# Graph attention with Strassen products: the order of the q blocks and the x of group 3 in the first unit

### What does this kernel compute?

```python
output = einsum('bni,io->bno', x, weight)      # x: 128 x 128 x 512, float32
q = einsum('bni,io->bno', x, wq)
k = einsum('bni,io->bno', x, wk)
alpha = einsum('bno,bmo->bnm', q, k)
alpha = maximum(alpha, 0) * (adj != 0)
alpha = softmax(alpha, axis=1)
y = layernorm(x + einsum('bnm,bmo->bno', alpha, output))
```

### Which lines change?

In unit 1 alone, GpSimd takes the last rstd of the unit before and the four q blocks of `j` = 0 ahead of the first two t sums of group 3, and two blocks of `j` = 1 ahead of the last two. ScalarE takes the two halves of x of group 3 after the blocks 22 and 21 of `j` = 1, where they stood before and after the block 22 of `j` = 0, and the first half of t of group 3 after block 11 of `j` = 1. All other units keep their order.

```diff
@@ ScalarE
-                    if more and u > 1:
+                    early = more and u > 1
+                    if early:
                         split_x(2 * u + 1, 0)
                     normalise(before[-2])
                     split_c(u, 0, 22)
-                    if u == 1:
-                        split_x(2 * u + 1, 0)
-                    if more:
+                    if early:
                         split_x(2 * u + 1, 1)
                     split_c(u, 0, 21)
                     normalise(before[-1])
...
                     copy_p1(u, 1)
                     split_c(u, 0, 11)
                     split_c(u, 1, 22)
-                    if more:
+                    if early:
                         split_t(2 * u + 1, 0)
+                    if u == 1:
+                        split_x(2 * u + 1, 0)
                     split_c(u, 1, 21)
+                    if u == 1:
+                        split_x(2 * u + 1, 1)
                     split_c(u, 1, 12)
                     split_c(u, 1, 11)
+                    if u == 1:
+                        split_t(2 * u + 1, 0)
                     if more:
                         split_t(2 * u + 1, 1)
@@ GpSimd
                 inverse_deviation(before[-2])
-                if more:
+                if u == 1:
+
+                    inverse_deviation(before[-1])
+                    for which in BLOCKS:
+                        split_c(u, 0, which)
                     sum_t(g, 0)
                     sum_t(g, 1)
-                inverse_deviation(before[-1])
-                if more:
+                    split_c(u, 1, 22)
+                    split_c(u, 1, 21)
                     sum_t(g, 2)
                     sum_t(g, 3)
-                for which in BLOCKS:
-                    split_c(u, 0, which)
-                split_c(u, 1, 22)
-                split_c(u, 1, 21)
+                else:
...
```

More of the change, by code:

```diff
@@ L743, in _ @@
                 inverse_deviation(before[-2])
-                if more:
+                if u == 1:
+                    inverse_deviation(before[-1])
+                    for which in BLOCKS:
+                        split_c(u, 0, which)
                     sum_t(g, 0)
                     sum_t(g, 1)
-                inverse_deviation(before[-1])
-                if more:
+                    split_c(u, 1, 22)
+                    split_c(u, 1, 21)
                     sum_t(g, 2)
                     sum_t(g, 3)
-                for which in BLOCKS:
-                    split_c(u, 0, which)
-                split_c(u, 1, 22)
-                split_c(u, 1, 21)
+                else:
+                    if more:
+                        sum_t(g, 0)
+                        sum_t(g, 1)
+                    inverse_deviation(before[-1])
+                    if more:
+                        sum_t(g, 2)
+                        sum_t(g, 3)
+                    for which in BLOCKS:
+                        split_c(u, 0, which)
+                    split_c(u, 1, 22)
+                    split_c(u, 1, 21)
                 if more:
```

### What did one profiled run look like?

One profiled execution on the slowest core, in us unless ns is written; L12 is line 12 of the kernel. 1 busy time (PEld: TensorE's weight loads), 2 busy tenths in 40 slices (PEclk: granted clock), 3 DMA queues, 4 the chain that ended last, 5 costly groups with the idle time before them and its releaser, 6 DMA issues.

```text
span 874.2 us, 13887 instructions
## 1 busy us (share of the span) xinstructions
PE 863.0 (99%) x4900; PEld 786.8 (90%) x4900; DVE 607.1 (69%) x1591; ACT 496.2 (57%) x947; POOL 649.2 (74%) x480
## 2 busy tenths in 40 slices
PE   9999999999999999999999999999999999999996
PEld 6978999898998989989898998989989899998996
DVE  5866767767676776767668576776767667677676
ACT  5744655647465564655646465564655546566453
POOL 4979787788778787787878778787787887867531
PEclk9999999999999999999999999999999999999998
DMA  8241624426253361624426253361524516344141
GB/s 323 69 151 49 211 94 125 150 82 208 73 169 97 109 205 49 198 78 130 173 72 213 79 157 109 104 210 49 184 82 127 186 60 197 106 132 133 42 140 49
DMA packets 46869, 113.10 MB, mean 129 GB/s; under 512 B 5200, under 2 KB 5200, under 8 KB 42576
## 3 DMA queue, kind: packets, MB, share of 16 engines
q1 hardware_dynamic: 46800, 112.22, 39.5%
HBM read 78.64 MB, written 33.55 MB: 128 GB/s over the span
## 4 chain that ended last, share of the span: by engine, by line
PE 93%; POOL 5%; DMA 1%; ACT 1%; DVE 1%; issue 0%; POOLq 0%; SPq 0%
PE vs_psum L451 29%; PE vs_psum L467 20%; PE vs_psum L442 18%; PE q_psum L442 14%; PE out_psum L484 3%; PE out_psum L479 3%; PE out_psum L487 3%; POOL t_sum L693 1%; POOL t_lo L698 1%; POOL moving_lo L704 1%; POOL s_lo L709 1%; DMA xT_raw<-xT 1%; POOL x_lo L667 1%; PE q_psum L364 0%; PE out_psum L364 0%; PE out_psum L482 0%
## 5 line engine op out<-in xcount | busy, mean ns | idle before, releaser
L667 POOL TENSOR_TENSOR x_lo<-xT_raw,x_hi 128x1024 fp32r<-128x1024 f32 x61 | 145.8, 2401 | 83.0 <-ACT x_hi L528 62.2
L572 ACT ACTIVATE x_rows<-x_rows,shift,rstd 128x512 f32<-128x512 f32 x127 | 103.7, 817 | 129.2 <-DVE shift L886 129.2
L698 POOL TENSOR_TENSOR t_lo<-t_sum,t_hi 128x1024 fp32r<-128x1024 f32 x62 | 148.6, 2408 | 37.5 <-ACT t_hi L536 37.5
L451 PE MATMUL vs_psum<-moving_hi,x_hi 128*128 128x384 f32 x512 | 171.7, 335 | 0.0
L451 PE MATMUL vs_psum<-moving_lo,x_hi 128*128 128x384 f32 x512 | 171.5, 335 | 0.0
L451 PE MATMUL vs_psum<-moving_hi,x_lo 128*128 128x384 f32 x512 | 171.4, 335 | 0.0
L704 POOL TENSOR_TENSOR moving_lo<-tmp,moving_hi 128x512 fp32r<-128x512 f32 (+1 forms) x96 | 119.4, 1264 | 38.5 <-ACT moving_hi L549 38.5
L467 PE MATMUL vs_psum<-moving_hi,x_hi 128*128 128x256 f32 x512 | 143.8, 281 | 1.7 <-POOL moving_lo L704 1.7
L467 PE MATMUL vs_psum<-moving_hi,x_lo 128*128 128x256 f32 x512 | 144.4, 282 | 0.0
L467 PE MATMUL vs_psum<-moving_lo,x_hi 128*128 128x256 f32 x512 | 144.3, 282 | 0.0
L549 ACT ACTIVATE moving_hi<-tmp 128x512 fp32r<-128x512 f32 (+1 forms) x128 | 77.5, 609 | 73.1 <-DVE tmp L794 72.7
(11 more groups left out here) (120 smaller groups left out, 1988.2 us busy)
## 6 DMA issues: line engine op xcount, KB each, us to landing
xT_raw<-xT SPq DMA_DIRECT2D x32, 1024.0 KB, 5.3
x_rows<-rows SPq DMA_DIRECT2D x128, 256.0 KB, 3.7
y_rows<-x_rows SPq DMA_DIRECT2D x128, 256.0 KB, 2.9
adj<-adjT SPq DMA_DIRECT2D x32, 256.0 KB, 4.3
wqk_raw<-wqkT SPq DMA_DIRECT2D x4, 512.0 KB, 5.2
w_raw<-w SPq DMA_DIRECT2D x1, 1024.0 KB, 12.1
```

The costliest lines, as they stand in the source:

```text
L451: mm = nc.tensor.matmul(vs_psum[:, E % 2, V0:V0 + LEFT], data[:, slot, i, E % PACK, :], mov[:, i, 0:3, :], start=(n == 0), stop=(n == 3 * ...
L572: nc.scalar.activation(x_rows[:, E % RING, :], x_rows[:, E % RING, :], ACT.Identity, bias=shift[:, c:c + 1], scale=rstd[:, c:c + 1]).then_ ...
L667: nc.gpsimd.tensor_tensor(x_lo[:, g % 3, 2 * part:2 * part + 2, :, :], xT_raw[:, 2 * part:2 * part + 2, :, :], f32(x_hi[:, g % 3, 2 * part ...
L698: nc.gpsimd.tensor_tensor(t_part(t_lo, u, g, 2 * part), t_sum[:, 2 * part:2 * part + 2, :, :], f32(t_part(t_hi, u, g, 2 * part)), ALU.subt ...
```

### How fast was the old version?

| | |
|---|---|
| time, median of 3 runs | 877.16 us (876.15 to 877.74) |
| profiled execution: time | 876.3 us |
| profiled execution: span | 874.2 us |
| TensorE matmul busy | 863.0 us (99%) |
| GpSimd busy | 649.2 us (74%) |
| VectorE busy | 607.1 us (69%) |
| ScalarE busy | 496.2 us (57%) |
| mean granted TensorE clock | 0.997 |

### What happened to the run time?

Change in run time: -0.36%.

The changed kernel takes 873.5 us (873.13 to 873.82, 6 runs) where the kernel before took 877.14 us, measured beside it (876.15 to 878.02, 6 runs). The ratio is 0.9964, with a 95% interval from 0.9954 to 0.9974: 3.6 us faster. The profiled execution took 873.82 us with a span of 871.9 us, against 876.3 and 874.2 us before. So the two profiles differ by 2.3 to 2.5 us only, and the medians by 3.6. Where the rest may come from is asked in the last experiment.

The account below looks back on a forecast made before the run. TensorE, busy 99% of the span, was taken to bound the kernel. The chunk that VectorE splits was to begin 2.9 us sooner, all of it reaching the end: 877.16 - 2.9 = 874.3 us, range 873.2 to 875.8.

Parts of the forecast that it names:

- Both stops come from in-order engines behind one load: TensorE's stops in the first Strassen unit, worth about 3.6 us, both start from the late load of x of group 3.
- The rstd and four low parts should run inside GpSimd's idle 5.23 us: Unit 1, GpSimd: the last rstd and four low parts of q fit in its 5.23 us wait for x.
- The first stop should vanish: TensorE's 1.47 us wait for u2 of the second output half goes, as ScalarE's copy no longer waits for group 3.
- GpSimd's last low part should end near 64.7 us: GpSimd's last two low parts of q end near 64.7 us, before TensorE wants them at about 66.8.
- VectorE's two splits (its own low parts) were to take 2.8 us and end at 67.8, leaving TensorE 0.7 us of waiting: Second stop, unit 1: shrinks to about 0.7 us; splits 2.8 us, ending at 67.8, with GpSimd's t sums until about 67.3.
- 2.9 us in all, so 874.3 us: VectorE's chunk begins near 67.9 instead of 70.82, and all 2.9 us reach the end, as later units wait nowhere.
- The stops' term: The 2.9 us by which TensorE's chunk split by VectorE should begin sooner, near 67.9 instead of 70.82.
- No new wait that would turn it round: Slower case: t sums and late x delay VectorE's splits and group 3's low parts, about 878.5 us; chance of slower 0.04.

Follow-up runs that it names:

- the last experiment: The kernel before, unchanged, profiled twice more, one execution of each cluster of its times: 876.63 us and 878.52 us.

### Why was the prediction right, and which sizes in it were off?

**The main cause.** In the kernel before, GpSimd and ScalarE stood idle for the late load of x of group 3 (GpSimd for 5.23 us), with work of unit 1 that did not need x queued behind it. TensorE paid with two stops of 1.47 and 1.69 us in the first Strassen unit. The change puts that work ahead of the load's readers. The first stop went, the second shrank to 1.14 us, and the kernel went from 877.14 to 873.5 us. Against two profiles of the kernel before with the clock at 1.00 around the stops, a stretch of unit 2 starts 2.4 and 2.7 us earlier (at 120.37 and not at 122.74 or 123.11 us). This is the part that is shown. Against a profile in which the granted clock fell behind the stops it is 4.59 us (124.96), of which the fall cost 1.54. The median of before lies between these, and so does the gain of 3.6 us.

**Both stops come from in-order engines behind one load: right, and both halves of the change are needed.** With the last rstd alone moved ahead of GpSimd's t sums (its sums of blocks of x), the kernel took 877.65 us against 876.97 of the kernel before, since GpSimd still ended its sixth low part at 70.4 us and the second stop grew to 2.38 us. With ScalarE's part alone it took 876.27 us, which can't be told from the kernel before. With GpSimd's new order but x left ahead on ScalarE it took 875.83 us: GpSimd then waited 4.33 us for ScalarE, which waited 3.09 us for the load, and its profile was no shorter from unit 1 to unit 2 than that of the kernel before (78.65 us in both, 76.22 in the changed kernel).

**The rstd and four low parts should run inside GpSimd's idle 5.23 us: only in part.** The low parts could start only behind ScalarE's high part, at 53.95, and ended at 59.01 us, 2.4 us after that idle time had ended in the kernel before (56.63). The first t sum came 2.3 us later for it, but the sixth low part still ended where it was forecast.

**The first stop should vanish, GpSimd's last low part should end near 64.7 us: right.** There was no stop, and it ended at 64.9.

**VectorE's two splits (its own low parts) were to take 2.8 us and end at 67.8, leaving TensorE 0.7 us of waiting: too small.** They took 1.68 and 1.76 us, ended at 68.4, and the wait was 1.14 us. The forecast had GpSimd's t sums end at 67.3 and VectorE 0.5 us behind them. It did end 0.55 us behind, but the last t sum was itself stretched, from 1.29 to 1.73 us, and ended at 67.85. That the t sums are the cause is shown: with them moved behind the splits, these took 1.29 us, the stop went, and the kernel took 871.96 us. The Trainium skill's page "SBUF — State Buffer", section "Who interferes with whom", says that a VectorE instruction with two inputs in SBUF contends with a GpSimd instruction that reads SBUF. The trace agrees: both of these splits read SBUF twice, and the additions of VectorE that read one input from PSUM kept their 0.69 us beside a busy GpSimd.

**2.9 us in all, so 874.3 us: two misses that pull opposite ways.** The term of the stops was too large, the sum had no term for what comes behind them, and it is partly luck that 874.3 came within 0.8 us of the 873.5 measured. The stops' term: the chunk of VectorE's splits was to start 2.9 us sooner. It started 2.4 us sooner than in the profile that the forecast was read from (68.45 against 70.82), and unit 2 by the same 2.4; against a later profile with the clock at 1.00 it is 2.7. The missing term: that profile showed a clock of 1.00 around both stops, and was of the faster cluster of executions (876.3 us), while the 877.16 us it was subtracted from lies between the two clusters. Adding 1.54 us in about every second execution to 2.4 or 2.7 gives an estimate of 3.2 to 3.5 us. It takes the one profiled pair for all executions.

**No new wait that would turn it round: right.** The chain of waits of the changed kernel is TensorE for 98% of the span. With a load of 256 KB issued ahead of x, the changed kernel still took 873.68 us, and GpSimd's first reader of x waited for nothing.

Open: what decides whether the clock falls. It fell behind stops of 1.94 and 1.68 us in one execution, and did not behind 1.65 and 1.69 us in another, nor behind 2.07 and 1.65 us in a third, with ScalarE's part alone. Of the ten executions of that kernel only one (877.78 us, not the profiled one) was in the upper range. Nor was the landing of x moved far enough to price it by a time.

### What carries over to other kernels?

When an in-order engine idles for a load, look at what is queued behind the first reader of that load: work that doesn't need it belongs ahead, on every engine of the chain, as one that still waits hands the wait on. Two stops that end with the same late producer aren't two prices: shorten the producer's queue, not the first stop. Where the runs of a kernel fall into two clusters, profile one execution of each before subtracting anything from the median.

### What did the runs show of the hardware?

- TensorE's granted clock can fall behind a single stop. Behind a stop of 2.38 us it read 0.50 (1.2 GHz) from 72 to 74 us and 0.65 in the next 2 us, and was at 1.00 again from 76. In the kernel before, a fall behind stops of 1.94 and 1.68 us cost 1.54 us. Where the slow stretch lay between the two stops, its cost was hidden in the second.
- Two VectorE subtractions of 128 x 512 with both inputs in SBUF took 0.69 us each with GpSimd idle. Begun while a GpSimd instruction of 128 x 512 ran, such a subtraction ended 0.54 to 0.58 us after that instruction, in all 18 cases of unit 1 in nine traces, and took 0.69 to 1.79 us by how much of that instruction was left. A GpSimd instruction of that size begun while such a subtraction ran was stretched in turn, from 1.29 to between 1.70 and 1.76 us.
- A ScalarE instruction beside it changed nothing: the same subtraction took 0.69 us beside one of 128 x 1024.
